# Routing shared between VectorE, ScalarE and GpSimd, orders changed in the first chunks, and unread products placed in TensorE's waits of the last attention batch

## The chip, the cores and the metric

The kernel runs on one core of a Trainium2 chip, as one program. The metric is the device time of a run in microseconds (us). The core has TensorE (matrix products and transposes into PSUM), VectorE, ScalarE, GpSimd and SyncE (which issues DMAs); in the profile they are PE (PEld is its weight load), DVE, ACT, POOL and SP. Each engine works through its own list of instructions in order, and the lists are tied together by semaphores alone.

## What is computed

The input x has 4 batches of 1024 tokens of 128 numbers. Two blocks follow each other, each of the form x = x + s * silu(f), where s and f are computed from the layer norm xn of x.

- Block 0: s is causal attention (softmax over scores that are masked where they are zero below the diagonal too); f is a mixture of 8 experts, in which each token goes to the expert with the largest routing logit: `square(relu(x @ fc))` and then `proj`, both 128 to 512 to 128.
- Block 1: s is a deformable attention with 16 heads and 4 points. The sampled grid is 14 rows high and one wide, so a sample is a sum over 14 rows of the values with weights relu(1 - |position - row|), times a softmax over the points, and then two output products. f is a feed-forward of 128 to 512 to 128 with 8 rank-16 lora experts, of which each token takes its best two.

## The kernel before, in words

Tokens lie in 32 tiles of 128 (`TILES`), in 8 groups or chunks of four tiles (`GROUPS`, `GROUP`), in 4 batches of 8 tiles (`BATCH`, `BT`). All instruction lists are written out by hand, one function per engine; what an engine does next is the order in its function, and what it waits for are the `wait_ge` calls.

**The start.** VectorE takes moments of each group and normalises it (line 1290); GpSimd computes the inverse deviation in between (lines 475 and 476). TensorE turns each group (line 921, `xn_block_turn`), ScalarE copies it out (`xnT_out`), and TensorE makes values and routing logits (line 928, `values`), which ScalarE copies out as logits and values (lines 657 and 659, `values_out`). While it has nothing to do, TensorE multiplies a tile of ones that nothing reads (line 910, `keep_running`): 8 products, 10, and 5 more between the turns of the first two groups. In between come the first queries and scores.

**Attention.** Each of the 32 rows of tiles goes through query, scores, mask with a maximum (VectorE, lines 1383 to 1387), exponential (ScalarE, line 697, `exponentials`), transposes of the probabilities (TensorE, line 971, `prob_turn`), copies of these, and the product with the values (line 984, `mix`), which VectorE scales and keeps (`s_out`, line 1399). The loop `attention` runs ahead: at position p, TensorE does the query of p + 4, the scores of p + 3 and the transposes of p + 1. The rows are taken in the order 7, 0, 6, 1, 5, 2, 4, 3 of their length. Exponentials of the first two rows stand behind the whole loop over groups in ScalarE's list.

**Routing.** In the first attention batch VectorE does the routing beside its masks: maximum and one-hot (positions 0 and 1), copies of the ranks and counts that TensorE has summed (`counts`, lines 1333 and 1334, at position 3), a running count (`count_before`), tiles per expert, and from position 6 four operations over 32 x 8 numbers that give each token its slot (lines 1356 to 1365), with a last sum (line 1368). Then GpSimd scatters the 32 tiles by slot with indirect DMAs (line 499).

**Experts.** 39 slots of 128 tokens go through two products (lines 1052 and 1060); GpSimd scatters the results back. The last attention batch is begun before and ended behind this stage.

**Block 1.** GpSimd forms s * silu(f) and adds it to x (`gated`, line 543, and `mix_x`, line 549; both together are `mixed`), VectorE takes moments (`mixed_stats`), GpSimd computes the deviation and a shift (`deviation`, `mixed_shift`), and the chunk is normalised, turned (line 1105, `xn_turn`) and projected (lines 1124 and 1131, `project`). ScalarE computes distances and hats of the sampled rows (line 776 and 786), in three parts (`ROW_PARTS`); VectorE chooses the lora experts (`choices`, lines 1523 to 1537), TensorE spreads them to masks (lines 1146 and 1149), VectorE multiplies the masks in (lines 1563 and 1565), and TensorE runs the feed-forward. GpSimd weights and sums the sampled rows (lines 563 to 575). Chunk 0 starts the normalisation of chunk 2 and so on: at the end of GpSimd's part of chunk c stands `mixed(c + 2)`. The first chunks are written out, and the middle ones run in a loop.

Of the kernel before, what the change touches and what calls it, by code (L numbers as in the profile page):

```python
# [32 lines left out]
AX = mybir.AxisListType  # L33
# [92 lines left out]
def build(nc, x, consts, wq, wk, w_vr, fc, projT, w_value, w_point, w_outT, w_proj, loraA_T, wiT,  # L126
# [4 lines left out]
    with ctx:  # L131
# [181 lines left out]
        last_gate_ready = sem("last_gate_ready")  # L313
        idle_rows_ready = sem("idle_rows_ready")
# [151 lines left out]
        def _(pool):  # L466
# [26 lines left out]

            pool.wait_ge(slots_known, 1)
# [115 lines left out]
            gated(1)  # L610
            deviation(GROUPS)
            mixed_shift(0)
            mix_x(1)
# [29 lines left out]
        def _(act):  # L643
# [26 lines left out]

            xnT_out(0)
# [22 lines left out]
            def exponentials(n, p):  # L694
                act.wait_ge(masked_max, n + 1)
                row = score[p % 4][:, 0:width(ORDER[p])]
                act.activation(row, row, ACT.Exp, bias=nmax[:, p % 4:p % 4 + 1], accum_out=ssum[:, p % 4:p % 4 + 1]).then_inc(prob_ready, 1)  # L697
# [27 lines left out]
            with act.Fori(0, ATT1) as b:  # L725
                attention(b, True)
# [53 lines left out]
            def hats(c, k, part):  # L780

                first, last = ROW_PARTS[part]
                if part == 1:
# [101 lines left out]
            hats(0, 0, 1)  # L885
# [3 lines left out]
            row_values_out(0)  # L889
            act.wait_ge(s_kept, 1 + TILES)  # L890
# [13 lines left out]
        def _(pe):  # L904
            ones = const("ones")

            def keep_running(turns):

                for _ in range(turns):
                    pe.matmul(bank[3], idle_rows[:, 0:P], idle_rows[:, :], start=True, stop=True)  # L910
# [77 lines left out]
            def attention(b, more, beside={}, begun=False):  # L988
                for p in range(BT):
# [17 lines left out]
            keep_running(5)  # L1007
# [261 lines left out]
        def _(dve):  # L1269
# [60 lines left out]
            def counts():  # L1330

                dve.wait_ge(rank_done, 1)
                dve.tensor_copy(rank[:, :, :].rearrange("p t e -> p (t e)"), bank[4][:, 0:TILES * E0])
                dve.tensor_copy(tile_count[:, :, :].rearrange("p t e -> p (t e)"), bank[4][:, TILES * E0:2 * TILES * E0]).then_inc(counts_kept, 1)

            def count_before():
# [3 lines left out]
                steps.link(ins)  # L1340

            def expert_tiles():
                steps.link(dve.tensor_tensor(cmp[:, :, :], each(ahead[:, TILES - 1, :], TILES), over(const("tile_rows"), E0), ALU.is_gt))
# [3 lines left out]
            def tile_experts():  # L1347
# [3 lines left out]
                dve.tensor_scalar(first_row[:, :], first_row[:, :], float(P), None, ALU.mult)  # L1351
# [3 lines left out]
            def earlier_tiles():  # L1355
                steps.link(dve.tensor_tensor(ahead[:, :, :], ahead[:, :, :], tile_count[:, :, :], ALU.subtract))

            def plus_rank():
                steps.link(dve.tensor_tensor(ahead[:, :, :], ahead[:, :, :], rank[:, :, :], ALU.add))

            def plus_first_row():
                steps.link(dve.tensor_tensor(ahead[:, :, :], ahead[:, :, :], over(first_row[:, :], TILES), ALU.add))

            def own_expert():
# [339 lines left out]
```

## Time and profile before

| | |
|---|---|
| median of 3 runs | 407.87 us (407.76 to 410.31) |
| the profiled execution | 408.77 us, of which 406.9 us from the first to the last instruction |
| TensorE busy | 375.5 us (92% of the span) |
| VectorE busy | 305.0 us (75%) |
| ScalarE busy | 249.9 us (61%) |
| GpSimd busy | 237.4 us (58%) |
| mean granted TensorE clock | 0.983 of full |
| chain that ended last | PE 63%, DVE 16%, ACT 9%, issue 8% |

The chain is followed back from the last instruction to what released it. A busy share is an average over stages, so the rows further down are taken from one stage each. A granted clock of 1.00 is 2.4 GHz for TensorE, 0.50 is 1.2 GHz.

### The profile page before, as it was taken

The numbers are of one execution on the slowest core, as the hardware profiler recorded it, in microseconds if no ns is written. First come the engines' busy times: TensorE is split into PE (matmuls) and PEld (weight loads), VectorE is DVE, ScalarE is ACT, GpSimd is POOL, SyncE is SP. The second block draws the span as 40 slices with busy tenths as digits, with TensorE's granted clock in tenths as the row PEclk, the third lists the DMA queues.
The fourth block names the chain that finished last, engine by engine and source line by source line (L and its number), as shares of the span: only waits on it lengthen the run. The fifth ranks groups of instructions, "written<-read, shape, count | busy, mean of one in ns | idle before, by whom it ended". The sixth has DMA issues, their size and how long they took to land.

```text
span 406.9 us, 8512 instructions
## 1 busy us (share of the span) xinstructions
PE 375.5 (92%) x2233; PEld 278.9 (69%) x2234; DVE 305.0 (75%) x902; ACT 249.9 (61%) x563; POOL 237.4 (58%) x237
## 2 busy tenths in 40 slices
PE   6798888999999999999967897899999999999996
PEld 2676656777789999999846545566665657575746
DVE  3976898878747555655696788777989898999663
ACT  1366546657734443434536996296877969595953
POOL 1640004777607666666554635958869596959570
PEclk9899999999999999999998999699999999999999
DMA  8699003111135666665160000000000000000001
GB/s 242 189 270 147 3 28 96 53 45 47 45 96 161 199 193 193 187 192 158 50 176 16 2 0 1 0 27 0 28 1 20 8 0 26 0 26 0 27 1 52
DMA packets 33179, 30.58 MB, mean 75 GB/s; under 512 B 3089, under 2 KB 26386, under 8 KB 33026
## 3 DMA queue, kind: packets, MB, share of 16 engines
q1 hardware_dynamic: 30450, 25.41, 23.8%
q0 software_dynamic: 2272, 4.67, 3.3%
q8 instruction: 11, 0.18, 0.2%
q10 hardware_dynamic: 432, 0.20, 0.2%
q14 instruction: 14, 0.11, 0.1%
HBM read 20.93 MB, written 9.34 MB: 74 GB/s over the span
## 4 chain that ended last, share of the span: by engine, by line
PE 63%; DVE 16%; ACT 9%; issue 8%; SPq 1%; DMA 1%; POOL 0%; DVEq 0%; ACTq 0%; POOLq 0%
PE psum L1060 9%; PE psum L1052 8%; PE psum L1181 7%; PE psum L1176 5%; PE psum L1187 5%; PE psum L1207 5%; PE psum L1124 3%; PE psum L971 3%; PE psum L984 2%; PE psum L960 2%; DVE hidden L1384 2%; DVE score L1386 2%; PE psum L1217 2%; PE psum L928 2%; ACT v_tok L776 2%
## 5 line engine op out<-in xcount | busy, mean ns | idle before, releaser
L499 POOL DMA_INDIRECT xs_sorted<-xn_tok,slot x32 | 35.4, 1106 | 49.6 <-DVE slot L1369 40.2
L518 POOL DMA_INDIRECT g_rows<-ys,row_token x39 | 41.7, 1070 | 29.2 <-POOL row_token L510 8.4
L697 ACT ACTIVATE score<-score,nmax 128x1024 f32<-128x1024 f32 (+7 forms) x32 | 24.8, 775 | 33.7 <-DVE nmax L1387 33.6
L1060 PE MATMUL psum<-projT_sb,hT 128*128 x312 | 42.5, 279 | 0.1
L1052 PE MATMUL psum<-xsT,g_all 128*128 128x128 f32 x312 | 42.3, 279 | 0.1
L825 ACT ACTIVATE projT_sb<-psum,cols 128x512 f32<-128x512 f32 x32 | 22.0, 686 | 31.4 <-PE psum L1181 31.2
L984 PE MATMUL psum<-v_tok,probT 128*128 128x128 f32 (+1 forms) x288 | 39.2, 282 | 1.5 <-DVE s_tok L1399 0.9
L737 ACT ACTIVATE xnT_stage<-psum 128x128 f32<-128x128 f32 x39 | 10.8, 277 | 46.2 <-PE psum L1060 41.8
L1052 PEld LDWEIGHTS psum<-xsT,g_all 128*128 128x128 f32 x312 | 37.8, 191 | 1.9 <-issue 1.5
L1060 PEld LDWEIGHTS psum<-projT_sb,hT 128*128 128x128 f32 x312 | 37.9, 192 | 0.9 <-issue 0.3
L984 PEld LDWEIGHTS psum<-v_tok,probT 128*128 128x128 f32 x288 | 35.4, 194 | 4.3 <-DVE s_tok L1399 1.9
L960 PE MATMUL psum<-xnT,qT 128*128 (+4 forms) x96 | 36.4, 488 | 0.0
L1434 DVE TENSOR_SCALAR h_relu<-psum 128x512 f32<-128x512 f32 x39 | 27.0, 691 | 10.9 <-PE psum L1052 9.4
L971 PE MATMUL psum<-cst,score 128*128 128x128 f32 x144 | 22.4, 283 | 11.6 <-ACT score L697 11.0
L971 PEld LDWEIGHTS psum<-cst,score 128*128 128x128 f32 x144 | 16.5, 143 | 22.3 <-ACT score L697 15.1
L1207 PE MATMUL psum<-woT_sb,projT_sb 128*128 128x128 f32 x256 | 30.7, 278 | 0.5 <-DVE projT_sb L1583 0.5
L1207 PEld LDWEIGHTS psum<-woT_sb,projT_sb 128*128 128x128 f32 x256 | 29.2, 192 | 2.5 <-DVE projT_sb L1583 1.6
L1386 DVE CUSTOM_DVE_ANT_0 score<-score,hidden 128x1024 f32<-128x1024 f32 (+7 forms) x32 | 25.3, 790 | 6.0 <-DVE hidden L1384 6.0
L1181 PE MATMUL psum<-score,loraB_sb 128*128 128x512 f32 x64 | 29.0, 596 | 0.0
L1187 PE MATMUL psum<-xnT,loraB_sb 128*128 128x512 f32 x64 | 28.8, 592 | 0.0
L1441 DVE SCALAR_TENSOR_TENSOR ys<-xnT_stage,psum 128x128 f32<-128x128 f32 x39 | 11.2, 287 | 21.9 <-ACT xnT_stage L737 21.9
L563 POOL TENSOR_TENSOR xn_tok<-xn_tok,score 128x1024 f32<-128x1024 f32 x8 | 21.8, 2729 | 9.1 <-DVE score L1555 9.1
(210 smaller groups left out, 928.5 us busy)
## 6 DMA issues: line engine op xcount, KB each, us to landing
g_all<-in_fc SPq DMA_DIRECT2D x39, 256.0 KB, 2.9
xs_sorted<-zeros SPq DMA_DIRECT2D x1, 2515.5 KB, 24.2
xs<-xs_sorted SPq DMA_DIRECT2D x39, 64.5 KB, 2.4
x_tok<-in_x SPq DMA_DIRECT2D x4, 512.0 KB, 7.3
projT_sb<-in_projT SPq DMA_DIRECT2D x1, 2048.0 KB, 9.4
g_all<-g_rows SPq DMA_DIRECT2D x8, 256.0 KB, 3.9
out<-probT SPq DMA_DIRECT2D x4, 256.0 KB, 2.2
out<-score SPq DMA_DIRECT2D x3, 256.0 KB, 2.3
```

What stands on the lines that cost most here:

```text
L499: pool.indirect_dma_start(out=xs_dram, out_offset=bass.IndirectOffsetOnAxis(ap=slot[:, i:i + 1], axis=0), in_=xn_tok[:, i, :], in_offset=N ...
L518: pool.indirect_dma_start(out=g_dram, out_offset=bass.IndirectOffsetOnAxis(ap=row_token[v][:, :], axis=0), in_=ys[u][:, :], in_offset=None ...
L960: ins = pe.matmul(score_banks(p)[:, k:k + w], qT[p % 2][:, :], xnT[:, bass.ds(b * SEQ + k, w)], start=True, stop=True)
L971: ins = pe.transpose(tile_of(turn_bank(p, k // 4), k % 4), tile_of(score[p % 4], k), ident)
L984: ins = pe.matmul(tile_of(bank[7], 0), tile_of(probT[p % 2], k), token_tile(v_tok, BT * b + k), start=(k == 0), stop=(k == j))
L1052: ins = pe.matmul(tile_of(bank[2 + u % 2], k), tile_of(fc_stage[u], k), xsT[u % 2][:, :], start=True, stop=True)
L1060: ins = pe.matmul(tile_of(bank[6 + u % 2], 0), tile_of(hT[u % 2], k), projT_sb[:, bass.ds(at + k * D, D)], start=(k == 0), stop=(k == HB - 1))
L1181: pe.matmul(bank[f], tile_of(loraB_sb, f), lora1T, start=False, stop=True, skip_group_check=True).then_inc(inter1_done, 1)
L1187: pe.matmul(bank[f], tile_of(loraB_sb, f), lora21T, start=False, stop=True, skip_group_check=True).then_inc(inter2_done, 1)
L1207: ins = pe.matmul(tile_of(bank[2 * (t // 2) if last else 0], t), tile_of(hsum[f], t), woT_sb[:, f, :], start=False, stop=(f == FB - 1), sk ...
L1386: steps.link(dve.tensor_tensor_reduce(row, row, hidden[:, 0:w], 1.0, FLOOR, ALU.add, ALU.max, top_of))
L1434: dve.tensor_scalar(h_relu[u % 2][:, :], bank[2 + u % 2], 0.0, None, ALU.max).then_inc(h_ready, 1)
```

## The change

- VectorE's two copies of ranks and counts become ScalarE's, at position 3 of the first batch, which is now written out ahead of ScalarE's loop. The four slot operations become GpSimd's; they write `rank` where they wrote `ahead`. VectorE keeps the last sum, at position 6 in place of 7. Three semaphores are new.
- ScalarE does the exponentials of the first two rows ahead of the copies of the last group's values.
- The five unread products between the first two turns go; five and six stand in the last attention batch, at positions 4 and 5, into bank 0.
- GpSimd does `gated(1)` behind `mixed_shift(0)`, and in chunk 0 `mixed(2)` ahead of `sum_points(0)`.
- ScalarE's Relu of the second part of chunk 0 stands behind the copies of the turned chunk 1, of the chosen experts and of the row values; the distances of that part stay ahead of these.

```diff
+            pool.wait_ge(ahead_ready, 1)
+            steps.link(pool.tensor_tensor(rank[:, :, :], rank[:, :, :], tile_count[:, :, :], ALU.subtract))
+            steps.link(pool.tensor_tensor(rank[:, :, :], rank[:, :, :], ahead[:, :, :], ALU.add))
+            pool.wait_ge(first_row_ready, 1)
+            steps.link(pool.tensor_tensor(rank[:, :, :], rank[:, :, :], over(first_row[:, :], TILES), ALU.add))
+            pool.tensor_tensor(rank[:, :, :], rank[:, :, :], onehot[:, :, :], ALU.mult).then_inc(own_slots_ready, 1)
...
+                if first:
+                    mixed(c + 2)
                 sum_points(c)
                 if not first:
                     product(c - 1)
                     finish(b - 1 + k, 1 - k)
+                    if last < 1:
+                        mixed(c + 2)
                 if last < 1:
-                    mixed(c + 2)
                     deviation(GROUPS + c + 2)
...
             mixed(0)
-            gated(1)
             deviation(GROUPS)
             mixed_shift(0)
-            mix_x(1)
+            mixed(1)
...
                 if g + 1 < GROUPS:
                     xnT_out(g + 1)
+                else:
+                    exponentials(0, 0)
+                    exponentials(1, 1)
                 values_out(g)
...
+            def counts():
+
+                act.wait_ge(rank_done, 1)
+                act.activation(rank[:, :, :].rearrange("p t e -> p (t e)"), bank[4][:, 0:TILES * E0], ACT.Copy)
+                act.activation(tile_count[:, :, :].rearrange("p t e -> p (t e)"), bank[4][:, TILES * E0:2 * TILES * E0], ACT.Copy).then_inc(counts_kept, 1)
...
-            exponentials(0, 0)
             score_out(2, 2)
             q_out(3, 3)
-            exponentials(1, 1)
...
-            with act.Fori(0, ATT1) as b:
+            attention(0, True, {3: counts})
+            with act.Fori(1, ATT1) as b:
                 attention(b, True)
...
             hats(0, 0, 0)
-            hats(0, 0, 1)
+            distances(0, 0, 1)
             xT_out(1, 1)
             chosenT_out(0)
             act.wait_ge(bias_rows_ready, 1)
             row_values_out(0)
+            hats(0, 0, 1, begun=True)
...
+                    if not more and p == 4:
+                        pe.wait_ge(qT_ready, TILES)
+                        keep_running(5, 0)
+                    if not more and p == 5:
+                        keep_running(6, 0)
...
             xn_block_turn(0)
-            keep_running(5)
...
             def slots():
-                steps.link(dve.tensor_reduce(slot_f[:, :], ahead[:, :, :], AX.X, ALU.add))
+                dve.wait_ge(own_slots_ready, 1)
+                steps.link(dve.tensor_reduce(slot_f[:, :], rank[:, :, :], AX.X, ALU.add))
...
-            routing = {0: own_experts, 1: first_expert, 3: count_before, 4: expert_tiles, 5: tile_experts,
-                       6: in_turn(earlier_tiles, plus_rank, plus_first_row), 7: in_turn(own_expert, slots)}
+            routing = {0: own_experts, 1: first_expert, 3: count_before, 4: expert_tiles, 5: tile_experts, 6: slots}
```

## Rows read from the trace of the kernel before

**Rows 1.** Busy time by stretch (us, instructions) for each engine, then granted clock, DMA share, GB/s.

```profile
35.00:68.00 33.00, 28.78 (x182) 21.82 (x180) 28.94 (x96) 17.79 (x47) 2.03 (x2) 1.00 0.28 56
68.00:112.00 44.00, 41.88 (x272) 32.25 (x271) 33.60 (x113) 31.05 (x78) 33.37 (x31) 1.00 0.15 47
262.00:403.00 141.00, 140.50 (x682) 89.69 (x681) 117.75 (x306) 108.49 (x224) 101.78 (x67) 1.00 0.05 14
```

**Rows 2.** The same view of stretches at the low clock: PE, PEld, DVE, ACT, POOL.

```profile
11.75:15.00 3.25, 3.25 (x12) 1.86 (x12) 3.25 (x20) 0.60 (x1) 2.10 (x4) 0.50 0.30 77
216.75:219.50 2.75, 2.75 (x15) 2.75 (x14) 0.96 (x6) 1.74 (x5) 0.00 (x0) 0.50 0.00 0
254.50:260.50 6.00, 5.08 (x11) 3.05 (x12) 5.19 (x5) 1.98 (x2) 5.92 (x3) 0.50 0.00 0
```

**Rows 3.** Timeline of the start: start, duration (us), engine, line, operation [idle before].

```profile
12.40 2.34 PE L910 MATMUL psum<-idle_rows 128*128 128x512 bf16 x5
17.16 1.19 PE L928 MATMUL psum<-w_vr_sb,xnT 128*128 128x136 f32 x8 [0.34 <-ACT v_tok L659]
```

**Rows 4.** Timeline around the first exponential.

```profile
30.89 0.15 DVE L1387 TENSOR_SCALAR nmax<-smax 128x1 f32<-128x1 f32 x1
32.19 0.20 ACT L657 ACTIVATE lg<-psum 128x32 f32<-128x32 f32 x1 [1.74 <-PE psum L928]
32.76 1.15 ACT L697 ACTIVATE score<-score,nmax 128x1024 f32<-128x1024 f32 x1
34.25 1.06 PE L971 MATMUL psum<-cst,score 128*128 128x128 f32 x8 [1.88 <-ACT score L697]
```

**Rows 5.** Timeline of routing on VectorE in the first attention batch.

```profile
48.62 0.41 DVE L1334 COPY tile_count<-psum 128x256 f32<-128x256 f32 x1
60.71 0.41 DVE L1356 TENSOR_TENSOR ahead<-ahead,tile_count 128x256 f32<-128x256 f32 x1
```

**Rows 6.** Timeline: GpSimd's products, and one VectorE maximum beside one and alone.

```profile
25.08 0.39 POOL L491 TENSOR_TENSOR b_out_mat<-cst,cols 128x128 f32<-128x128 f32 x1
207.48 1.26 POOL L543 TENSOR_TENSOR xnT_stage<-g_all,s_tok 128x512 f32<-128x512 f32 x1 [0.26 <-SPq L441]
207.62 1.54 DVE L1386 CUSTOM_DVE_ANT_0 score<-score,hidden 128x384 f32<-128x384 f32 x1 [0.18 <-DVE hidden L1384]
46.62 0.56 DVE L1386 CUSTOM_DVE_ANT_0 score<-score,hidden 128x384 f32<-128x384 f32 x1 [0.19 <-DVE hidden L1384]
```

**Rows 7.** Timeline of the last attention batch, TensorE and ScalarE.

```profile
214.39 0.77 PE L971 MATMUL psum<-cst,score 128*128 128x128 f32 x5 [2.09 <-ACT score L697]
217.78 0.59 ACT L762 ACTIVATE xnT<-psum 128x512 f32<-128x512 f32 x1
219.14 1.93 PE L1124 MATMUL psum<-w_point_sb,xnT 128*128 128x200 f32 x8
```

**Rows 8.** Timeline of the first chunk: a Relu, and TensorE's first mask.

```profile
229.44 1.06 ACT L786 ACTIVATE v_tok<-v_tok 128x1024 f32<-128x1024 f32 x1
231.60 0.37 PE L1146 MATMUL psum<-chosenT,spread 16*128 16x512 bf16 x1 [1.51 <-ACT chosenT L814]
```

**Rows 9.** Timeline of the second chunk, and one VectorE comparison a chunk later.

```profile
244.99 1.68 POOL L575 TENSOR_TENSOR score<-xnT 128x896 f32<-128x896 f32 x1 [7.64 <-DVE xnT L1577]
248.06 1.26 DVE L1535 TENSOR_TENSOR chosen<-cst,top_f 128x32 f32<-128x32 f32 x1
272.22 0.18 DVE L1535 TENSOR_TENSOR chosen<-cst,top_f 128x32 f32<-128x32 f32 x1
252.19 0.37 PE L1149 MATMUL psum<-chosenT,spread 16*128 16x512 bf16 x1
253.99 0.68 DVE L1563 TENSOR_TENSOR score<-psum,xnT 128x512 f32<-128x512 f32 x1
255.41 1.09 PE L1105 MATMUL psum<-cst,xn_stage 128*128 128x128 f32 x4 [2.85 <-DVE xnT L1565]
261.67 1.02 PE L1131 MATMUL psum<-xnT,loraA_sb 128*128 128x512 f32 x2
```

More of the change, by code:

```diff
@@ L313, in build @@
         last_gate_ready = sem("last_gate_ready")
+        ahead_ready, first_row_ready, own_slots_ready = sem("ahead_ready"), sem("first_row_ready"), sem("own_slots_ready")
         idle_rows_ready = sem("idle_rows_ready")
@@ L669, in score_out, with exponentials @@
                 act.activation(score[p % 4][:, 0:w], score_banks(p)[:, 0:w], ACT.Copy).then_inc(score_kept, 1)
+            def exponentials(n, p):
+                act.wait_ge(masked_max, n + 1)
+                row = score[p % 4][:, 0:width(ORDER[p])]
+                act.activation(row, row, ACT.Exp, bias=nmax[:, p % 4:p % 4 + 1], accum_out=ssum[:, p % 4:p % 4 + 1]).then_inc(prob_ready, 1)
             xnT_out(0)
@@ L691, in folds_out @@
                 act.activation(spread[:, :], const("spread")[0:2 * E1, :], ACT.Copy).then_inc(spread_ready, 1)
[L694 to L697, printed above, removed]
             def probT_out(n, p):
@@ L778, in distances, with hats @@
                     ins.then_inc(abs_ready, 1)
-            def hats(c, k, part):
+            def hats(c, k, part, begun=False):
                 first, last = ROW_PARTS[part]
-                if part == 1:
+                if part == 1 and not begun:
                     distances(c, k, part)
@@ L905, in _, with keep_running @@
             ones = const("ones")
-            def keep_running(turns):
+            def keep_running(turns, at=3):
                 for _ in range(turns):
-                    pe.matmul(bank[3], idle_rows[:, 0:P], idle_rows[:, :], start=True, stop=True)
+                    pe.matmul(bank[at], idle_rows[:, 0:P], idle_rows[:, :], start=True, stop=True)
             pe.wait_ge(idle_rows_ready, 1)
@@ L1328, in first_expert @@
                 dve.tensor_tensor(onehot[:, :, :], over(const("first_key"), TILES), each(lmax[:, :], E0), ALU.is_equal).then_inc(onehot_ready, 1)
[L1330 to L1334, printed above, removed]
             def count_before():
@@ L1339, in count_before @@
                     ins = dve.tensor_tensor_scan(ahead[:, :, e], const("ones")[:, 0:TILES], tile_count[:, :, e], 0.0, ALU.mult, ALU.add)
-                steps.link(ins)
+                ins.then_inc(ahead_ready, 1)
             def expert_tiles():
+                dve.wait_ge(ahead_ready, 1)
                 steps.link(dve.tensor_tensor(cmp[:, :, :], each(ahead[:, TILES - 1, :], TILES), over(const("tile_rows"), E0), ALU.is_gt))
@@ L1350, in tile_experts @@
                 steps.link(dve.tensor_tensor(first_row[:, :], tiles_end[:, :], exp_tiles[:, :], ALU.subtract))
-                dve.tensor_scalar(first_row[:, :], first_row[:, :], float(P), None, ALU.mult)
+                dve.tensor_scalar(first_row[:, :], first_row[:, :], float(P), None, ALU.mult).then_inc(first_row_ready, 1)
                 steps.link(dve.tensor_reduce(slot_expert[:, :], cmp_slot[:, :, :], AX.X, ALU.add))
                 dve.tensor_scalar(expert_col[:, :], slot_expert[:, :], float(E0 - 1), float(HD), ALU.min, ALU.mult).then_inc(experts_known, 1)
[L1355 to L1364, printed above, removed]
-                steps.link(dve.tensor_tensor(ahead[:, :, :], ahead[:, :, :], onehot[:, :, :], ALU.mult))
             def slots():
-                steps.link(dve.tensor_reduce(slot_f[:, :], ahead[:, :, :], AX.X, ALU.add))
+                dve.wait_ge(own_slots_ready, 1)
+                steps.link(dve.tensor_reduce(slot_f[:, :], rank[:, :, :], AX.X, ALU.add))
                 dve.tensor_copy(slot[:, :], slot_f[:, :]).then_inc(slots_known, 1)
-            def in_turn(*parts):
-                return lambda: [part() for part in parts]
-            routing = {0: own_experts, 1: first_expert, 3: count_before, 4: expert_tiles, 5: tile_experts,
-                       6: in_turn(earlier_tiles, plus_rank, plus_first_row), 7: in_turn(own_expert, slots)}
+            routing = {0: own_experts, 1: first_expert, 3: count_before, 4: expert_tiles, 5: tile_experts, 6: slots}
             def mask(n, p):
@@ L1418, in _ @@
             probT2_out(0, 0)
-            attention(0, True, routing, {3: counts})
+            attention(0, True, routing)
             with dve.Fori(1, ATT1) as b:
```

## The prediction

> **What bounds the kernel now.** I read the busy times by stage first, then the chain of work that ended last, then the timeline wherever that chain leaves TensorE, because only there can an edit of order pay. The reader is to see three kinds of stage [rows 1]. In the first attention batch (35 to 68 us) VectorE is busy 28.94 of 33 us and TensorE 28.78, and the chain runs through VectorE almost without a break: taking work from VectorE pays there. In the next two batches TensorE is busy 41.88 of 44 us, and from 262 us on 140.50 of 141: whatever those stages start earlier by, they end earlier by, and nothing in them hides a delay. Between 197 and 262 us the chain changes engine every few microseconds, and TensorE falls to its 1.2 GHz level twice (a granted clock of 0.50 over 216.75 to 219.50 and over 254.50 to 260.50, as at the start over 11.75 to 15.00) [rows 2]. Before these falls it had done little: it sat idle for 2.09 us ahead of 214.39 [rows 7] and for 2.85 us ahead of 255.41 [rows 9]. In the slow stretches it is busy 2.75 of 2.75 and 5.08 of 6.00 us, so the clock is what the chain pays for there.
>
> **The sum, part by part** (each against the profiled execution's own 408.77 us).
>
> *The five products taken from the start.* They take 2.34 us, at the low level [rows 3, 2]. But VectorE, which makes the normalised tiles that TensorE turns, is busy 3.25 of those 3.25 us [rows 2], so what is freed is mostly spent waiting for VectorE. Upper end: 2.34 us gained. Lower end: the clock comes back one group later, and eight products that now take 1.19 [rows 3] take twice that, 1.2 lost. With VectorE as the pace, I take 0.
>
> *The first two exponentials ahead of the last values.* Now TensorE waits 1.88 us for the first exponential, up to 34.25, because ScalarE does it only at 32.76 [rows 4], behind the copies of the last group. Before those copies ScalarE is idle for 1.74 us, and the second row's maximum, which the new wait needs, is there at 30.89 + 0.15 = 31.04 [rows 4]. So 1.15 us of exponential and a second, an eighth as wide, fit into that gap; behind the wait stand the last values' copies, for which TensorE's first transposes of probabilities then wait, and they end at about 32.9 as before. TensorE starts at 32.95 instead of 34.25: **1.3 gained**. Below: 0, if the masks come over a microsecond late.
>
> *Routing shared.* VectorE loses two copies of 0.41 [rows 5], but the scan behind them waits for ScalarE's copies instead: nothing, hidden by ScalarE's free time; both copies, 0.8, if that is gone, since TensorE's next query waits for them too. It further loses four sums and products of 0.41, as the one shown: 1.7 us off the chain [rows 5]. GpSimd takes these four. It does 128 elements in 0.39 and 512 in 1.26 [rows 6]; 256 come to about 0.68, so 2.7 in all, long done before the slots are reduced. GpSimd's scatter stands behind them, but it waits for the slots anyhow, which now come one position sooner; its indirect DMAs all start earlier. The price is on VectorE: beside a GpSimd product of 1.26 a masked maximum took 1.54, where it takes 0.56 undisturbed [rows 6]: 0.98 lost, 0.78 of GpSimd's time. At that rate the four cost 2.1. Upper end 1.7, if VectorE is not hindered; by the nearest row 1.7 - 2.1, **0.4 lost**, which I take; lower end, hindrance for all of GpSimd's time, 1.0 lost.
>
> The Trainium skill speaks against this part: "SBUF — State Buffer", section "Who interferes with whom", says that the port pair that VectorE and GpSimd share is an exclusive lock, held for the whole instruction, against VectorE instructions with two SBUF inputs. By that rule the part costs 1.0 and the sum below would be 5.9 in place of 6.5; the rows show 78% of such a lock. The time would be 402.0, inside the forecast's own range.
>
> *The last attention batch: eleven products in TensorE's waits.* Six stand in the wait of 2.09 us [rows 7], five in the one before it; at the full level five take half of 2.34 [rows 3], 1.2, and six 1.4. They need only queries long copied, and behind them stand transposes that wait for an exponential anyway. If TensorE thereby stays at 2.4 GHz past 216.75, the first projection starts when ScalarE has copied its input, 217.78 + 0.59 = 218.37, not at 219.14: 0.77; and its eight products, 1.93 [rows 7] with the first 0.7 us at the low level [rows 2], lose another 0.35. **1.1 gained**. Lower end: the clock falls anyway, as a third idle stretch before 216.75 is not filled, and five products outlast a wait that has become shorter: 1.2 lost.
>
> *GpSimd's order there.* The gate product of the second chunk no longer runs beside VectorE's masked maximum at 207.62, which gets its 0.98 back [rows 6]. It then runs back to back with the sum behind it, beside the mask of the last row, and takes as much there. 0, between -0.98 and +0.98. The second chunk's statistics, which wait for that sum, have their own later wait for TensorE.
>
> *ScalarE's order in the first chunk.* The Relu of 1.06 us at 229.44 stands ahead of the copies that release TensorE's masks at 231.60, after a wait of 1.51 [rows 8]. It moves behind them and behind the row values: **1.0 gained**. GpSimd needs those hats only after it is done with the rows before them, which covers the delay; without that cover the 1.0 comes back.
>
> *The third chunk's mixing ahead of the sums.* GpSimd is idle for 7.64 us before its sums at 244.99 [rows 9]; the two mixing operations, 1.26 each [rows 6], fit in. Now they run after the sums, beside VectorE's choices: one comparison took 1.26 where the same takes 0.18 a chunk later (two such) [rows 9], 2 us on the chain, and the statistics wait for the mixing's end. That gone, VectorE is ready for the two lora products when TensorE's masks end, 252.19 + 0.37 = 252.56; two of 0.68 [rows 9] pipelined end at about 253.75, and TensorE resumes then, not at 255.41: 1.65. The idle stretch shrinks from 2.85 to 1.2, so the clock should hold: of 5.08 busy microseconds at the low level [rows 2] half, 2.5, is the upper end, 0 the lower; 2.4, since the projection then waits a little for ScalarE. **4.0 gained**: the first lora product, which ends at 261.67 + 1.02 = 262.69 [rows 9], ends at 258.7 plus what came before.
>
> *Handed back later.* GpSimd does not come forward as far as TensorE, so one such collision as above, 1.08, can return in the next chunk. Between 0 and 1.1; half, **0.5 lost**.
>
> Sum: 1.3 - 0.4 + 1.1 + 1.0 + 4.0 - 0.5 = 6.5. 408.77 - 6.5 = 402.3. That execution lies 0.90 above the median of the runs shown (407.87), so I forecast **401.4**.
>
> **Rivals.**
> (1) *The clock falls all the same* in the last batch and the second chunk. For it: idle stretches of 1.2 us remain, and TensorE's work between is thin. Against: the granted clock is 1.00 in all of 35 to 112, with TensorE only 87% busy in the first part [rows 1]. Then 1.1 and 2.4 are gone: 407.87 - 3.0 = 404.9.
> (2) *The front pays nothing*: VectorE's chain gives back in lock waits what the exponentials win, and the sharing of the routing does nothing. For it: 0.98 lost at one maximum [rows 6]. Against: 1.3 us is won before any GpSimd product runs. 407.87 - 5.6 = 402.3.
> (3) *Slower: the start stays at 1.2 GHz.* The five products kept TensorE busy 3.25 of 3.25 us while the clock was low, and the low stretch ends with them [rows 2, 3]. If it stays low through all eight groups of values, each group's products cost 1.19 more: 9.5, so 407.87 - 6.5 + 9.5 = 410.9, and past 412 if the scores among them slow down too. It decides from six groups on. Against: after each of the other two falls the clock came back under work alone [rows 2], and transposes and values at half speed keep TensorE busy.
>
> **How the numbers follow.** My forecast 0.56, (1) 0.21, (2) 0.16, (3) 0.07. About 1% (4.1 us; below 403.8 or above 412) is what can be told from no change. Faster by more: nearly all of the forecast's cases and most of (2), a little of (1): 0.65. Within: most of (1), the bad ends of the others, the mild half of (3): 0.28. Slower: 0.07. The low end, 398.4, is the forecast with 1.7 on the routing and 0.98 from GpSimd's order, less rounding; the high end, 406.5, takes in (1) with the start's 1.2 and a little more.
>
> **What would show it.** Transposes of probabilities start near 33 us, less any shift from the start. VectorE's mask work at 50 to 53 and 57 to 59 us is longer by 1 to 2 us in all beside GpSimd. The scatter starts earlier by more than the first batch's own gain. The clock is 1.00 from 200 to 400; if not, (1). The masks of the first chunk follow the loraT copy about 1 us sooner. VectorE's choices at 245 take under 3 us. If the clock after 12 us is 0.50 for more than two groups, (3). I am wrong if the way from that lora product's end (262.69 now) to the end of the span (406.9) becomes longer by more than 1 us, or if the first exponential does not come earlier.

## The result and the profile after

The changed kernel takes **401.2 us** (401.11, 401.20, 403.52) where the kernel before takes 407.87: a ratio of 0.9835, interval 0.9806 to 0.9865. Its profiled execution took 401.11, with a span of 399.3 (406.9 before). Run again beside its variants, the same code took 405.01 against 408.75, with a ratio on record of 0.9893, interval 0.9857 to 0.9930 (the two medians alone would give 0.9909). Both are gains, 6.7 and 3.7 us; why they differ by some 3 us is the main finding below.

The page of the changed kernel, its engines and its chain of waits (share by engine, then by line): TensorE's part of the chain fell from 63% to 52%; VectorE's rose from 16% to 20% and ScalarE's from 9% to 16%.

```profile
PE 371.7 (93%) x2238; PEld 275.5 (69%) x2240; DVE 304.7 (76%) x896; ACT 250.6 (63%) x565; POOL 239.1 (60%) x241
...
PE 52%; DVE 20%; ACT 16%; issue 10%; SPq 1%; DVEq 0%; ACTq 0%
```

The timeline of the changed kernel (start, duration, engine, line, operation, and in brackets the idle time before it with its releaser):

```profile
29.73 1.15 ACT L684 ACTIVATE score<-score,nmax 128x1024 f32<-128x1024 f32 x1
...
32.33 1.09 PE L990 MATMUL psum<-cst,score 128*128 128x128 f32 x8 [0.56 <-ACT v_tok L669]
...
48.48 0.72 POOL L496 TENSOR_TENSOR rank<-rank,tile_count 128x256 f32<-128x256 f32 x1 [22.70 <-DVE ahead L1356]
49.28 0.85 POOL L497 TENSOR_TENSOR rank<-rank,ahead 128x256 f32<-128x256 f32 x1
49.74 1.08 DVE L1389 CUSTOM_DVE_ANT_0 score<-score,hidden 128x640 f32<-128x640 f32 x1 [0.19 <-DVE hidden L1387]
...
55.81 0.73 POOL L499 TENSOR_TENSOR rank<-rank,first_row 128x256 f32<-128x256 f32 x1 [5.68 <-DVE first_row L1369]
56.62 0.74 POOL L500 TENSOR_TENSOR rank<-rank,onehot 128x256 f32<-128x256 f32 x1
56.81 1.10 DVE L1387 TENSOR_SCALAR hidden<-score 128x1024 f32<-128x1024 f32 x1
...
106.27 7.14 SPq L410 DMA_DIRECT2D xs<-xs_sorted  x5
...
226.41 0.37 PE L1169 MATMUL psum<-chosenT,spread 16*128 16x512 bf16 x1 [0.56 <-ACT chosenT L832]
...
241.83 0.19 DVE L1537 TENSOR_TENSOR chosen<-cst,top_f 128x32 f32<-128x32 f32 x1
...
248.69 0.63 PE L1128 MATMUL psum<-cst,xn_stage 128*128 128x128 f32 x4 [1.31 <-DVE xnT L1568]
...
250.80 3.55 DVE L1576 TENSOR_TENSOR xn_tok<-xn_tok,score 128x1536 f32<-128x1536 f32 x1 [1.66 <-ACT xn_tok L804]
252.70 1.02 PE L1154 MATMUL psum<-xnT,loraA_sb 128*128 128x512 f32 x2
254.38 1.70 DVE L1580 TENSOR_TENSOR xnT<-xn_tok 128x768 f32<-128x768 f32 x1
...
259.24 1.53 DVE L1518 TENSOR_TENSOR hidden<-score,cat_max 128x256 f32<-128x256 f32 x1
260.69 2.71 DVE L1586 SCALAR_TENSOR_TENSOR projT_sb<-psum,neg_bi,projT_sb 128x512 f32<-128x512 f32 x4
...
262.81 0.39 PE L1225 MATMUL psum<-bo_parts,ones_bf 3*128 3x512 bf16 x1 [1.12 <-DVE projT_sb L1586]
263.46 2.72 PE L1230 MATMUL psum<-woT_sb,projT_sb 128*128 128x128 f32 x22 [0.27 <-DVE projT_sb L1586]
```

Read beside the rows of before: the first exponential runs at 29.73, not 32.76, and TensorE's wait behind it shrinks from 1.88 to 0.56 [rows 4]. The masks of the first chunk start 5.19 us earlier [rows 8]. The comparison among VectorE's choices of lora experts takes 0.19, not 1.26, and TensorE waits 1.31 for the next turned tiles, not 2.85 [rows 9]. The second chunk's first lora product ends at 253.72, not 262.69: 8.97 us gained. At the end of the span 7.6 are left.

To compare many executions I cut the span at TensorE's milestones, and call each piece a leg: **A** runs from the first turned group of tiles to the first transposed probabilities; **B** to the products that fold weights and biases of block 1 together, behind the third attention batch; **C** to the first expert product; **D** to the first chunk's masks; **E** to the second chunk's masks; **F** to the third chunk's turned tiles; **G** to the second chunk's output products; **H** to the end. A row stands for one execution: `changed` is the changed kernel as first measured, `a_again` the same code later, `before_warm` an edit of the kernel before, and the others are edits of the changed kernel, told below. Worked out from the starts in each profiled execution (us):

```
                 A      B     C      D      E     F      G      H   span
before       22.65  77.60  4.10 115.65  20.36  3.45  15.18 136.31  406.9
changed      20.46  77.33  4.07 112.68  20.37  1.91  14.12 136.49  399.3
a_again      21.39  78.86  4.08 113.91  20.37  1.91  14.15 136.45  402.9
u_start      20.47  78.82  4.07 112.77  20.36  1.91  14.10 136.49  400.7
u_exp        22.85  77.32  4.07 113.05  20.37  1.91  14.15 136.47  401.8
u_route      20.45  77.64  4.46 113.21  20.36  1.92  14.13 136.46  400.6
u_idle       21.39  78.79  4.07 113.44  20.36  1.91  14.13 136.49  402.6
u_gps        20.47  77.30  4.07 113.87  20.37  1.91  14.12 136.51  400.6
u_hats       22.21  78.88  4.07 114.01  20.37  1.91  14.11 136.52  404.0
u_mix        22.41  78.78  4.10 112.72  20.37  3.45  14.15 136.41  404.1
v_warm       21.76  77.33  4.07 112.83  20.36  1.91  14.11 136.49  400.8
before_warm  23.10  77.62  4.07 113.71  20.37  3.46  14.14 136.43  404.9
v_late       21.39  78.78  4.07 112.84  20.37  1.91  12.93 138.93  403.1
v_sum2       21.53  77.32  4.07 113.69  20.37  1.91  16.81 137.53  405.3
```

Legs C, E, F and H repeat to 0.2 us wherever the code is the same. A, B and D come in two or three lengths, and the same code (changed, a_again) has different ones: there TensorE's clock decides. A stretch with a granted clock of 0.50 is called a fall below, and the mean clock is the granted clock over a whole execution.

### The profile page after: what moved, and what is told of

The parts are those of the page before. It is cut to its first block, busy times and chain, and to the rows that moved or that the text cites. A ratio compares the mean times of both kernels' runs of the same rounds, so it can differ in the third digit from the quotient of the medians.

```text
span 399.3 us, 8509 instructions
## 1 busy us (share of the span) xinstructions
PE 371.7 (93%) x2238; PEld 275.5 (69%) x2240; DVE 304.7 (76%) x896; ACT 250.6 (63%) x565; POOL 239.1 (60%) x241
## 4 chain that ended last, share of the span: by engine, by line
PE 52%; DVE 20%; ACT 16%; issue 10%; SPq 1%; DVEq 0%; ACTq 0%
PE psum L1075 9%; PE psum L1083 9%; PE psum L1204 5%; PE psum L1230 4%; PE psum L1199 3%; ACT xn_tok L794 3%; ACT v_tok L794 3%; DVE score L1389 3%; PE psum L990 3%; DVE hidden L1387 3%; PE psum L979 3%; PE psum L1210 3%; PE psum L1003 2%; PE psum L1147 2%; DVE stats L1299 2%
## 5 line engine op out<-in xcount | busy, mean ns | idle before, releaser
L526 POOL DMA_INDIRECT g_rows<-ys,row_token x39 | 40.8, 1046 | 32.6 <-DVE ys L1444 12.1
L1003 PE MATMUL psum<-v_tok,probT 128*128 128x128 f32 (+1 forms) x288 | 38.4, 279 | 1.2 <-DVE s_tok L1402 0.8
L1389 DVE CUSTOM_DVE_ANT_0 score<-score,hidden 128x1024 f32<-128x1024 f32 (+7 forms) x32 | 26.1, 816 | 6.0 <-DVE hidden L1387 6.0
```

Of the source, the lines that this page charges most:

```text
L526: pool.indirect_dma_start(out=g_dram, out_offset=bass.IndirectOffsetOnAxis(ap=row_token[v][:, :], axis=0), in_=ys[u][:, :], in_offset=None ...
L1003: ins = pe.matmul(tile_of(bank[7], 0), tile_of(probT[p % 2], k), token_tile(v_tok, BT * b + k), start=(k == 0), stop=(k == j))
L1389: steps.link(dve.tensor_tensor_reduce(row, row, hidden[:, 0:w], 1.0, FLOOR, ALU.add, ALU.max, top_of))
```

## The experiments

**The changed kernel again.** No edit.

> The changed kernel itself, run beside the variants that undo its parts, since executions of one kernel differ by up to 6 us here and their mean granted clock differs with them. Theory: the clock falls in another place, or not at all, from one execution to the next, so that its times lie between 401 and 404 us with mean clocks of 0.992 to 0.999, and its median is 401.5 (0.984 of the kernel before). In that case the 0.6 us that the trace shows for the start belong to the place where the clock fell in that execution (at 8 to 12 us, beside products that nobody reads) and not to the five products. Rival: the first three executions were all lucky and the median is 402.5 or more (0.987).

Measured: 405.01 us (402.71 to 405.5), ratio 0.9893, mean clocks of 0.983 to 0.994. The rival holds. Windows of both executions (length, then busy us and instructions of PE, PEld, DVE, ACT, POOL; the granted clock; the share and GB/s of the DMAs), first the one profiled as the result, then this one:

```profile
8.00:12.00 4.00, 3.23 (x10) 0.99 (x8) 3.71 (x26) 0.00 (x0) 2.51 (x4) 0.57 1.01 249
12.00:20.00 8.00, 5.50 (x42) 4.67 (x42) 8.00 (x47) 4.10 (x10) 5.15 (x8) 1.00 0.70 193
60.00:68.00 8.00, 7.15 (x53) 6.22 (x54) 6.25 (x23) 6.09 (x16) 5.66 (x6) 1.00 0.40 128
210.00:222.00 12.00, 9.04 (x54) 6.80 (x53) 9.56 (x43) 8.79 (x24) 7.85 (x15) 1.00 0.06 16
250.00:258.00 8.00, 7.80 (x25) 4.16 (x24) 7.10 (x6) 3.83 (x7) 7.01 (x5) 1.00 0.00 0
```

```profile
8.00:12.00 4.00, 3.67 (x12) 1.37 (x11) 3.71 (x26) 0.13 (x1) 2.51 (x4) 1.00 1.01 247
12.00:20.00 8.00, 6.26 (x37) 5.46 (x36) 8.00 (x47) 3.65 (x8) 5.15 (x8) 0.79 0.68 196
60.00:68.00 8.00, 6.31 (x40) 6.20 (x41) 5.29 (x21) 4.23 (x10) 5.13 (x5) 0.79 0.46 145
210.00:222.00 12.00, 10.06 (x57) 8.25 (x57) 9.19 (x33) 6.08 (x15) 6.35 (x11) 0.86 0.37 100
250.00:258.00 8.00, 6.69 (x24) 3.82 (x23) 5.92 (x6) 4.73 (x10) 7.28 (x4) 0.79 0.00 0
```

One execution had one fall, at 8 to 12 us, where TensorE ran almost only unread products. The other had four where work ran: its legs are longer by 0.93 in A, 1.53 in B, 1.23 in D, and 0.03 in G. A straight line through all 154 executions with a recorded clock, with one level for each kernel, gives 2.07 us (plus or minus 0.3) for each 0.01 of mean clock, and the kernel before 3.8 us (3.2 to 4.4) above the changed one. Where a difference "at equal clock" is given below, it is the distance between two kernels by this line. Of the other 2.9 us of the first measurement, 2.4 are that its three executions had clocks of 0.992 to 0.999, 0.996 in the mean, where the kernel before has 0.984. So at equal clock the change brings about 3.8 us, and most of the rest of the 6.7 was the clock of three executions.

**The start's five products back.** `+ keep_running(5)` behind `xn_block_turn(0)`.

> The changed kernel with the five unread products back in the start. Theory (the prediction's term of 0): VectorE sets the pace there, so no difference: 401.5 us, within 0.4 of the changed kernel. Rival A: the 0.6 us that the trace shows at the first values are theirs: 402.1. Rival B: the products hold the clock up behind 12 us, where some executions of the variants had 0.56 to 0.81: 0.5 to 1 us faster, 400.7.

Measured: 402.65 (401.53 to 403.55), ratio 0.9843, interval 0.9805 to 0.9881. Leg A is 20.47, with full clock, against 20.46 without them: they cost nothing. It was 2.4 us under the changed kernel run beside it, with a mean clock of 0.992 against 0.986. At equal clock it is 0.6 faster, plus or minus 0.9: not told apart. Rival B points the right way, and v_warm tests it harder.

**The exponentials back.**

```
                     xnT_out(g + 1)
-                else:
-                    exponentials(0, 0)
-                    exponentials(1, 1)
                 values_out(g)
...
+            exponentials(0, 0)
             score_out(2, 2)
             q_out(3, 3)
+            exponentials(1, 1)
```

> The changed kernel with the first two exponentials back behind the copies of the last values. Theory: all that the first transposes of probabilities come earlier is still there at the end: 1.3 us lost, 402.5 us (0.987 of the kernel before), and TensorE waits about 1.9 us ahead of its first transposes of probabilities. Rival (the prediction's second): VectorE's chain in the first attention batch takes it back, as it waits for GpSimd's products rather than for TensorE: under 0.4 lost, 401.2 to 401.6.

Measured: 403.6 (402.63 to 404.04), ratio 0.9890, and TensorE waits as before:

```profile
34.46 1.06 PE L989 MATMUL psum<-cst,score 128*128 128x128 f32 x8 [1.88 <-ACT score L684]
```

A is 22.85, with one fall in it, against a_again's 21.39 with one fall and the exponentials first: 1.46. Of this 1.33 is the wait itself (1.88 against 0.55 in a_again); the other 0.13 lies at the start, where the two falls differ. B is 77.32, like the changed kernel's 77.33: VectorE's chain takes nothing back. By the legs the rival falls; by whole times (0.9 slower at equal clock, plus or minus 1.0) it could not be told.

**The routing back on VectorE.** ScalarE's `counts` and GpSimd's four operations go, VectorE's old parts return:

```
-            pool.wait_ge(ahead_ready, 1)
-            steps.link(pool.tensor_tensor(rank[:, :, :], rank[:, :, :], tile_count[:, :, :], ALU.subtract))
...
-            attention(0, True, {3: counts})
-            with act.Fori(1, ATT1) as b:
+            with act.Fori(0, ATT1) as b:
...
+                       6: in_turn(earlier_tiles, plus_rank, plus_first_row), 7: in_turn(own_expert, slots)}
...
-            attention(0, True, routing)
+            attention(0, True, routing, {3: counts})
```

> The changed kernel with the routing wholly back on VectorE (its two copies, three sums and one product), the rest as changed. Theory: the four sums that VectorE saves, 1.5 us by the traces, are lost again in its masked products beside GpSimd's, 1.4 us, and the scatter that starts 4.9 us earlier has its rows long before they are read: no difference, 401.2 within 0.3 us (0.9835 of the kernel before). The prediction's own term gives 0.4 faster: 400.8. Rival: the earlier scatter or the two copies on ScalarE pay: 1 us slower, 402.2. By the exclusive lock of the Trainium skill, SBUF - State Buffer, Who interferes with whom, it would be 1.0 faster: 400.2.

Measured: 402.83 (402.38 to 403.91), ratio 0.9884. By time it can't be told from the changed kernel (0.1 at equal clock, plus or minus 0.9). The legs tell more: B is 0.31 longer and C 0.39, at full clock in both. In C TensorE waits for the sorted rows; here their transfer and that wait:

```profile
111.42 2.86 SPq L410 DMA_DIRECT2D xs<-xs_sorted  x5
...
114.35 0.33 PE L1052 MATMUL psum<-cst,xs 128*128 128x128 f32 x1 [0.28 <-DMA xs<-xs_sorted]
```

In the changed kernel that transfer runs at 106.27, ahead of need. That the earlier scatter gains these 0.39 in general is not shown: before and before_warm scatter as late, their last scatter ending 1.33 us ahead of C as here (1.32), and their C is 4.10 and 4.07. There the transfer started at most 1.35 us behind the last scatter's end, here 2.68. So sharing gains 0.3 by leg B, and 0.39 more in an execution whose scatter lands late. This lies between the theory's "no difference" and the rival's 1 us, and whole times cannot decide.

**Without the eleven products**, and **GpSimd's order undone.**

```
-                    if not more and p == 4:
-                        pe.wait_ge(qT_ready, TILES)
-                        keep_running(5, 0)
-                    if not more and p == 5:
-                        keep_running(6, 0)
```

> The changed kernel without the eleven products in TensorE's waits of the last attention batch. Theory: the clock falls to 0.50 at the first projection again, 1.4 us are lost: 402.6 us (0.987 of the kernel before), while the clock in the second chunk stays at 1.00 because the wait there stays short. Rival A: the second chunk's clock depends on these products too: 2.25 more, 404.9. Rival B: the stretch kept its clock because the start and the exponentials moved TensorE's idle stretches, not because of the products: nothing lost, 401.2.

Measured: 404.04 (401.79 to 405.86), ratio 0.9901; 0.6 below the changed kernel at equal clock, plus or minus 0.9. The clock is 0.86 in 210 to 222, as in a_again with the products. They did not keep the fall away there. Of the ten profiled executions with just these eleven products three fell between 214 and 220 us (a_again, u_gps and v_sum2), of the two without any there both (before and u_idle), of the two with more of them none (v_warm and before_warm). That leans towards the theory and is too few to show it. Rival A falls: the second chunk's clock is 1.00 in this execution.

```
             mixed(0)
+            gated(1)
             ...
-            mixed(1)
+            mix_x(1)
```

> The changed kernel with GpSimd's gate product of the second chunk back in its old place, ahead of the statistics. The prediction gave this part 0, between -0.98 and +0.98. The traces show TensorE's wait for an exponential near 208 us at 1.92 us in the kernel before and at 0.94 in the changed kernel without its eleven products. Theory: the part is worth its upper end, so 1.0 us is lost: at a like clock the way from the first expert product to the first turned tile of the attention rows grows from 98.9 to 99.9 us. Rival: the sum that follows runs beside the next mask instead, and takes it back: no difference.

Measured: 404.81 (402.46 to 406.25), ratio 0.9908; 0.6 above at equal clock, plus or minus 0.9: unclear. VectorE's masks, first in u_idle (new order), then in u_gps (old order):

```profile
207.49 0.56 DVE L1384 CUSTOM_DVE_ANT_0 score<-score,hidden 128x384 f32<-128x384 f32 x1 [0.18 <-DVE hidden L1382]
...
214.55 1.48 DVE L1384 CUSTOM_DVE_ANT_0 score<-score,hidden 128x512 f32<-128x512 f32 x1 [0.19 <-DVE hidden L1382]
```

```profile
204.68 1.65 DVE L1390 CUSTOM_DVE_ANT_0 score<-score,hidden 128x384 f32<-128x384 f32 x1 [0.18 <-DVE hidden L1388]
...
212.82 0.69 DVE L1390 CUSTOM_DVE_ANT_0 score<-score,hidden 128x512 f32<-128x512 f32 x1 [0.19 <-DVE hidden L1388]
```

The order moves the collision from one mask (1.65 against 0.56) to a later one (1.48 against 0.69). The way that the theory named, from the first expert product to the first turned tile of the attention rows, is 99.65, between 98.45 and 99.28 in the profiled executions of the new order; from there to the first projection the old order takes 2.31, the new one 2.91 to 3.00. So what the first mask costs is mostly given back, as the rival has it. D is 113.87, with a fall, against a_again's 113.91, with one too.

**ScalarE's order undone.** `hats(0, 0, 1)` in the place of `distances(0, 0, 1)`, and the later `hats(..., begun=True)` gone.

> The changed kernel with ScalarE's order in the first chunk undone (the Relu ahead of the transposed rows' copies again). Theory: TensorE's masks of the first chunk come 1.1 us later and nothing takes that back: 402.6 us, 1.1 above the changed kernel. Rival: GpSimd, which sets the second chunk through its collisions with VectorE, gets its rows earlier in exchange, and half or all of it is given back: 401.5 to 402.0.

Measured: 405.15 (403.04 to 408.54), ratio 0.9914; 1.3 above at equal clock, plus or minus 0.7. D is 114.01 at full clock, against 112.87 in the mean of the seven that keep the new order and their clock in that leg (112.68 to 113.21). G and H are unchanged: nothing is given back, and the theory holds.

**The third chunk's mixing back behind the sums.**

```
-                if first:
-                    mixed(c + 2)
                 sum_points(c)
...
-                    if last < 1:
-                        mixed(c + 2)
                 if last < 1:
+                    mixed(c + 2)
                     deviation(GROUPS + c + 2)
```

> The changed kernel with one part undone: the third chunk's mixing stands behind the sums again. The trace puts 3.8 us of gain on this part by the end of the first lora product of the second chunk (1.5 of it wait, 2.25 clock) and finds 1.4 us given back in the second chunk. Theory: the hand-back belongs to this part too (GpSimd does not come forward as far as TensorE), so 2.4 us are lost: 403.6 us, 0.989 of the kernel before; the clock falls to 0.50 again for some 5 us behind TensorE's wait for the xnT tile, and VectorE's choices take over 4 us. Rival A: the hand-back has another cause and stays, so 3.8 us are lost: 405.0. Rival B: the clock held because of the eleven products of the attention batch before, not because the wait became shorter; then the clock stays at 1.00 and only the wait comes back: 1.5 lost, 402.7.

Measured: 404.9 (402.85 to 408.87), ratio 0.9926; 1.0 above at equal clock, plus or minus 0.7. F grows by 1.54, to the wait of before. G stays at 14.15, although the clock is 0.61 in 254 to 258: the clock's part does not reach the end. VectorE's rows tell why, here in u_mix:

```profile
254.11 2.15 DVE L1573 TENSOR_TENSOR xn_tok<-xn_tok,score 128x1536 f32<-128x1536 f32 x1
...
264.35 3.33 DVE L1583 SCALAR_TENSOR_TENSOR projT_sb<-psum,neg_bi,projT_sb 128x512 f32<-128x512 f32 x4 [0.96 <-PE psum L1207]
```

In u_mix VectorE's sums wait 0.96 for TensorE. In the changed kernel VectorE runs from 250.80 to 263.40 with hardly a break, its row product takes 3.55 beside GpSimd, not 2.15, and TensorE waits for its sums. These are two chains of nearly equal length: what the clock frees on one, the other does not pass on. The theory's 2.4 was too much. Of the rivals, B is nearest in size (1.5), for another reason than its own, as the clock did fall.

**Two orders on VectorE meant to win back leg G.** v_sum2 puts `hidden_sum(c)` ahead of `token_parts` in the second chunk; v_late puts it inside, behind the copy of the logits.

> The changed kernel with one more edit: in the second chunk VectorE sums the hidden layer ahead of the next rows' logits and maxima, not behind them. In the trace TensorE waits 1.12 and 0.27 us for these sums, which wait for VectorE's row products of 3.55 us beside GpSimd's and then for 5 us of that other work. Theory: the 1.4 us handed back in the second chunk sit there, and come back: 400.1 us, 1.4 below the changed kernel. Rival: the other work, now later by 2.7 us, makes the choices late in its place, and TensorE waits for the next masks: no difference, or 1 us slower.

> The changed kernel with VectorE's hidden sums of the second chunk between the copy of the next rows' logits and their maxima (0.42 and 1.53 us), not behind these. With the sums ahead of the copy as well, the trace had TensorE wait 3.21 us for that copy, since it frees the bank that the sums are turned into; behind the copy that wait is gone. Theory: the way from the second chunk's turned tiles to its output products shrinks from 14.1 us to about 13, and 1 us is left at the end. Rival: ScalarE's exponentials of those rows come 2 us later, and the third chunk waits for them: nothing gained.

v_sum2 took 407.69 (0.9974), 3.0 slower at equal clock, plus or minus 0.8, which neither its theory nor its rival had. G grew to 16.81, as TensorE waited for the copy that now stands behind the sums:

```profile
266.28 1.55 PE L1219 MATMUL psum<-cst,score 128*112 128x128 f32 x8 [3.21 <-DVE score L1512]
```

v_late took 404.21 (0.9890). G shrank to 12.93, as its theory said, but H grew by 2.4, so that 1.2 is lost in all: its rival was right that TensorE then waits. The longest wait of TensorE between 250 and 300 us is now one stage on, for ScalarE (waited for; us in all, times, longest):

```profile
PE psum L1240 <- ACT xn_stage L837: 2.1, 1, 2.1
```

**Filling the waits.** Unread products in more of TensorE's waits, in the changed kernel (v_warm, shown) and in the kernel before (before_warm, which has seven where the changed kernel has five):

```
             xn_block_turn(0)
+            keep_running(5)
             for g in range(GROUPS):
+                if g in (0, 1):
+                    keep_running(2)
...
                     if not more and p == 5:
-                        keep_running(6, 0)
+                        keep_running(9, 0)
+                    if isinstance(b, int) and b == 0 and p in (6, 7):
+                        keep_running(5 if p == 6 else 8, 4 if p == 6 else 5)
                     if ahead and (p + 1 < BT or more):
                         prob_turn(b + (p + 1) // BT, (p + 1) % BT)
+                    if not more and p == 5:
+                        keep_running(4, 0)
```

> The changed kernel with unread products in more of TensorE's waits: the five of the start again and two more before each of the next two groups, five and eight in the waits of 1.3 and 1.95 us at the end of the first attention batch, nine in place of six and four more in the last batch. In its executions so far the clock fell at 12 to 20 (0.93 us a time), at 60 to 68 (1.5 us), at 216 to 222 (0.57 us) and at 250 to 258 us (nothing at the end), each time for some 3.4 us, in some executions and not in others. Theory: it falls behind stretches in which TensorE did little, so filled waits hold it up: a mean clock of 0.996 or more in most executions, 401.5 us, about 3 below the changed kernel beside the same runs of before (ratio 0.982). Rival: the falls do not depend on these products (in the last batch the eleven did not prevent one): clocks of 0.983 to 0.992 as before, 404.5 us (0.990).

> The kernel before with the same unread products in the same waits and nothing else of the change. Theory: it loses its falls too, but for those in the second chunk, where its wait of 2.85 us stays empty: 406.0 us, 2.5 below the kernel before (0.994). The rest of the change's gain, the 3.9 us that a fit over all executions gives at full clock, is what order alone brings, so it stays about 4 us behind the changed kernel so filled. Rival: no effect, 408.5.

Measured: v_warm **400.86 us** (400.57 to 402.61), ratio 0.9803, interval 0.9780 to 0.9826, with mean clocks of 0.996 to 1.000 in all five executions. Its interval lies wholly below that of the changed kernel's second measurement, and overlaps that of the first. Of the twelve executions of u_gps and v_late, measured beside it without these products, four reached 0.996. At equal clock it is 1.0 below the changed kernel, plus or minus 1.0, so what can be told is the clock. Its end of the first attention batch, then the same place in a_again:

```profile
60.10 1.89 PE L929 MATMUL psum<-idle_rows 128*128 128x512 bf16 x8
62.22 1.09 PE L990 MATMUL psum<-cst,score 128*128 128x128 f32 x8 [0.22 <-ACT score L684]
```

```profile
61.69 1.84 PE L990 MATMUL psum<-cst,score 128*128 128x128 f32 x8 [1.95 <-ACT score L684]
```

After an idle wait of 1.95 us eight transposes took 1.84 at the low level; after products in the wait they took 1.09, and leg B is 77.33, not 78.86. The pair shows what a fall costs there, not what prevents it: changed, u_exp, u_gps and v_sum2 have a leg B of 77.3 with that wait empty. The one fall left in v_warm lies at 12 to 16 us, where seven of the unread products took 3.19 us and A grew by 1.3. The kernel before, filled, took 408.2 (0.9976, interval 0.9949 to 1.0004), not the 406.0 of its theory; its rival, no effect, is nearer. Its mean clock rose only from 0.984 to 0.989: its profiled execution still fell at 8 to 16 us and, where the wait stays empty as its theory said, at 254 to 258. D shrank by 1.9 in that execution. It stays 4.1 us (3.4 to 4.8) above the changed kernel at equal clock, so the order's part of the gain is there with the waits filled too.

## Where the prediction was right and where it was wrong

The time, 401.4 forecast and 401.2 measured, came out by a sum in which several terms missed, and that they agree to 0.2 us is luck in part. For the profiled execution the sum says 402.3, and 401.11 came; the 0.90 taken off for the median hid that. With the mean clock of the second measurement the same code took 405.0, which the stated range takes in as well. What the legs show of the order alone, 1.3 from the exponentials, 0.3 from routing, 1.1 from ScalarE's order and 1.5 from the mixing, adds up to 4.2, beside the 3.8 at equal clock. Term by term:

- *Start's products, 0*: right for their own cost (20.47 and 20.46). In the profiled execution A gained 0.9 more than the exponentials, since the clock fell ahead of the work.
- *Exponentials, 1.3*: right, 1.33 in TensorE's wait. Nothing was taken back.
- *Routing, 0.4 lost*: wrong in sign; leg B gained 0.3. The mis-sized term is the 2.1 lost on VectorE. GpSimd's four took 3.04 us, longer than the 2.7 estimated, but cost VectorE 1.42 (its maxima came 0.68 later beside the first two, 0.74 beside the others). The rate had been taken from a mask with two inputs, and here that mask took only 1.08 for 0.82; most of the loss is in operations with one input tensor (L1387 took 0.93 for 0.49 and 1.10 for 0.69, L1371 0.51 for 0.18). The earlier scatter, which I priced at nothing, kept TensorE from a wait of 0.39 in C that one execution without it had. By the Trainium skill ("SBUF — State Buffer", "Who interferes with whom") one of the two engines is blocked outright while the other has the shared ports. The rows agree that VectorE waits, but over the whole part the loss was 47% of GpSimd's time.
- *Eleven products, 1.1*: not shown. Leg D at full clock is 1.7 shorter than before beyond ScalarE's part, but in a_again, with the products, the clock fell all the same. u_idle is not slower at equal clock. The step that failed is "if TensorE thereby stays at 2.4 GHz": it does in seven of the ten profiled executions with these products.
- *GpSimd's order, 0*: right as far as the runs can tell, and by the stated way: the collision moved to the later mask.
- *ScalarE's order, 1.0*: 1.1 by leg D, 1.3 at equal clock.
- *Mixing ahead of the sums, 4.0*: the wait came out (1.54 for 1.65), and the clock's 2.25 appeared at the lora product, but only 1.06 of it at the output products, in the kernel before, whose clock stayed low from 254.1 to 260.9 us. With a fall half as long (253.0 to 256.4 in a_again) the leg is 14.15, against 14.12 with none. The term was mis-sized because the next bound, VectorE's chain to the hidden sums, was not followed to its end.
- *Handed back, 0.5*: 1.4 by the sign set for it (144.2 us from that lora product to the end became 145.6, over the 1 us allowed). By that sign this part of the prediction was wrong. It is the same mistake, seen from the other side: TensorE came forward, and VectorE's chain did not.
- *Rival 1* (404.9, the clock falls all the same) meets the second measurement, 405.0, in number; I had given it 0.21. In place it does so only by half: of its 1.1 and 2.4, D lost 1.23 in a_again and G 0.03, and the rest was lost at the start and in the first attention batch, which it did not name. Rival 3, a start at 1.2 GHz throughout, appeared in no execution.

Open: why the clock falls in one execution and not in the next, which of the added products hold it up, and whether the changed kernel falls less often than the kernel before by itself. Its nine executions have clocks from 0.983 to 0.999.

## What to carry to other kernels

A term of a sum that hangs on TensorE's clock is a chance, not a gain: filling two waits ahead of it did not make it sure, and filling more of them did in the five executions taken. Read the granted clock in several executions before a part is credited with it. Cut the span at milestones and compare legs: a leg that repeats to 0.05 us prices an edit that whole times, 2 to 5 us apart, can't. When a wait is shortened, follow the other engine's chain to the next meeting point, since the gain ends there.

## What the runs showed of the hardware

- The same instructions ran with mean clocks of 0.983 to 0.999 from one execution to the next, and 0.01 cost 2.07 us. The Trainium skill ("TensorE: Matmul & The Clock Gate", "What's actually happening") states that the number of slow products at the start differs from run to run of one kernel. The traces agree: the same code was at 0.57 over 8 to 12 us and 1.00 over 12 to 20 in one execution, at 1.00 and 0.79 in another. The falls at 60 to 68 and 210 to 222 us differed in the same way.
- Low clock costs by its place: 1.53 us at 60 to 68, 0.93 at 12 to 20, and 0.03 at 250 to 258, where VectorE's chain is nearly as long.
- With unread products in more of the waits the mean clock was 0.996 or more in all five timed executions of v_warm; with eleven in the last batch alone it was so in two of nine. In the kernel before, where a wait of 2.85 us stays empty, they brought 0.989.
- VectorE's operations with one input tensor grew beside GpSimd's sums too: 0.93 for 0.49 us and 1.10 for 0.69.
